# A mixture-of-experts block on one core: the first tile loads of the expert stage, the waits of its end, and the way the output is stored

## The chip, the cores and the metric

The kernel runs on one core of one Trainium2 chip. The time is the device time of one execution in microseconds (us); the median of several runs is compared. A profile of one such execution is read beside it: its span runs from the first to the last instruction, and the execution's own time is a little longer. The engines are PE (matrix multiply) with its weight load PEld, DVE (vector), ACT (scalar), POOL (GpSimd) and SP (which here only starts transfers).

## What is computed

The input x is (4, 1024, 256) in float32, which is 4096 tokens of 256 values. Two residual layers follow each other: attention between the 256 features, then a mixture of 16 experts of which each token uses four.

```python
x = x + _layernorm(attention(_layernorm(x)))
t = rms_normed(_layernorm(x)) * norm_w            # per token
vals, idx = top_k(t @ gate_w.T + gate_b, 4)       # four experts of 16
G[token, idx] = softmax(vals)
h = einsum('mh,eoh->emo', t, w1) + b1
act = min(a, 7) * sigmoid(1.702 * min(a, 7)) * (clip(b, -7, 7) + 1)   # a, b: even and odd columns of h
y = einsum('emi,edi->emd', act, w2) + b2
x = x + _layernorm(_layernorm(x) + einsum('me,emd->md', G, y))
```

## The kernel before

Everything is written out by hand: each engine has one program, and semaphores order the engines among each other. There is no scheduler.

**The first part** (to about 220 us) does the attention, chooses the experts, and splits the experts' weights into high and low fp16 halves. For each of 32 token tiles (128 tokens; four batches b of eight tiles j) POOL scatters the tokens' rows with four indirect transfers into a table in DRAM, `expert_rows`, sorted by expert (`scatter`, L548). Each tile's transfers count on a semaphore of its own, `rows_sent[side][j]`.

**The expert stage** runs 79 steps of 256 sorted rows. SP's `load_tile` (L463 to L485) reads two numbers from tables (where the step's rows begin, and which expert's columns hold token number and gate), then starts a transposing load of the rows into one of four buffers, a small load of the token numbers and gates (`marks`), and at every fourth step a load of biases. Ahead of the first load, `all_sent` waits for all scatters. Per step PE does 24 matmuls (`first`, L1060) and, two steps later, 12 (`second`, L1073); DVE and ACT form the activation; ACT scales the result by the gates; POOL adds the two result tiles of a step to `result_sums` in DRAM by indirect accumulating transfers (`send`, L569). A send of step s also waits until the sends of step s-2 have landed. ACT turns X into the residual, tile by tile, inside the steps (L800).

Because PE has nothing to do until the first tile is there, it runs dummy matmuls first (`keep_busy`, L1005): 26 at the program's start, 12 (`WARM_STAGE`) before the stage, 20 (`WARM_END`) before the end's sums.

**The end** works on ten units of two or four token tiles (2, 2, six of 4, 2, 2). SP waits for all sends, then loads the two halves of the sums of each unit (`of_tiles`, L508). PE turns the gates, forms the bias product of a tile (`biases_of`, L1116) and adds the two loaded sums to it in PSUM with identity matmuls (L1125, L1126). A PSUM bank is used again for every eighth tile, so `biases_of(n)` waits until ACT has scaled tile n-8. DVE takes statistics of each tile (L1516), combines them (L1519, L1521), ACT forms the reciprocal deviation (L598, L603), DVE the offset (L1526), and ACT scales the unit's tiles (L834). DVE then adds the residual X (`finish`, L1505), and SP stores the unit to `out` (L511):

```python
for u, unit in enumerate(UNITS):
    for i, n in enumerate(unit):
        dve.wait_ge(ffn_summed, n + 1)
        last = dve.bn_stats(stats[:, i, :], sum_of(n))
    ...
    if u:
        finish(u - 1)
    dve.wait_ge(end_rstd_ready, u + 1)
    dve.scalar_tensor_tensor(out=end_bias[:, r, of], ...).then_inc(ffn_scale_ready, 1)
```

Of the kernel before, what the change touches and what calls it, by code (L numbers as in the profile page):

```python
# [5 lines left out]
ALU = mybir.AluOpType  # L6
# [47 lines left out]
def moe_block(nc, x, wq, wk, wv, wo, norm_w, gate_w, gate_b, w1, b1, w2, b2, out):  # L54
# [24 lines left out]
    WARM_START, WARM_STAGE, WARM_END = 26, 12, 20  # L79
# [22 lines left out]
    with ExitStack() as ctx:  # L102
# [3 lines left out]
        def sem(name):  # L106
            return ctx.enter_context(nc.semaphore(name))
# [105 lines left out]

        def of_tiles(i, unit):
            return got[:, i, unit[0] * D:(unit[-1] + 1) * D]
# [123 lines left out]
        finished = sem("finished")  # L339
# [41 lines left out]
        def _(sp):  # L381
# [83 lines left out]
            def load_tile(m, c):  # L465
                s = m * RING + c
                if not live(s):
                    return
                at = sp.value_load(step_row[0:1, bass.ds(s, 1)], min_val=0, max_val=ROW_MAX)
                at_mark = sp.value_load(step_mark[0:1, bass.ds(s, 1)], min_val=0, max_val=2 * (E - 1))  # L470
                own = rows[bass.ds(at, T), D:ROW][:, bass.ds(at_mark, 2)].rearrange("(h p) d -> p h d", p=P)
                if isinstance(s, int) and s == 0:
                    all_sent()

                wait(sp, h_done, 2 * (s - DATA + 1))
                sp.dma_start_transpose(uT2[:, c % DATA], rows[bass.ds(at, T), 0:D].bitcast(F16)
                                       ).then_inc(tile_loaded[c % DATA], 16)

                wait(sp, result_sent[c], 32 * m)
                sp.dma_start(marks[:, c], own).then_inc(marks_loaded[c], 16)  # L480

                if c % (RING // 2) == 0:

                    wait(sp, b_ready, s - RING // 2)
                    sp.dma_start(bias_ring[:, c:c + RING // 2, :],  # L485
                                 step_biases[:, bass.ds(s, RING // 2), :]).then_inc(bias_loaded[c // (RING // 2)], 16)

            sp.wait_ge(w_low, 3 * E)
            for c in range(RING):
                load_tile(0, c)  # L490
# [6 lines left out]

            for c in range(RING):
                sp.wait_ge(result_sent[c], 32 * sends_of(c))

            def in_dram(of, unit):

                b, j = divmod(unit[0], TB)
                return of[b * P:(b + 1) * P, j * D:(j + len(unit)) * D]
# [11 lines left out]
        def _(pool):  # L516
# [65 lines left out]
            for c in range(RING):  # L582
                send(ROUNDS - 1, c)

# [265 lines left out]
        def _(pe):  # L850
# [194 lines left out]
            pe.wait_ge(rows_sent[(B - 1) % 2][TB - 1], 16 * TOP * len(range((B - 1) % 2, B, 2)))  # L1045
# [57 lines left out]
            for b in range(B):  # L1103
# [5 lines left out]
                last.then_inc(gates_turned, 1)  # L1109
            pe.wait_ge(b2_ready, 1)  # L1110
# [21 lines left out]
        def _(dve):  # L1132
# [368 lines left out]
            def finish(u):  # L1501

                unit = UNITS[u]
                dve.wait_ge(scaled, unit[-1] + 1)
                dve.tensor_tensor(of_tiles(0, unit), of_tiles(1, unit), X[:, unit[0] * D:(unit[-1] + 1) * D],  # L1505
                                  ALU.add).then_inc(finished, 1)

            for c in range(RING):
                dve.wait_ge(result_sent[c], 32 * sends_of(c))
            dve.wait_ge(residual_ready, N // P)  # L1510
            for u, unit in enumerate(UNITS):
                r, of = u % 2, slice(0, len(unit))
                for i, n in enumerate(unit):
                    dve.wait_ge(ffn_summed, n + 1)
                    apart(dve)
                    last = dve.bn_stats(stats[:, i, :], sum_of(n))  # L1516
# [6 lines left out]
                if u:  # L1523
                    finish(u - 1)
# [3 lines left out]
            finish(len(UNITS) - 1)  # L1528
# [22 lines left out]
```

## Time and profile before

| | |
|---|---|
| median of 3 runs | 600.1 us (599.91 to 602.74) |
| the profiled execution: its own time | 600.63 us |
| its span | 598.8 us |
| PE busy | 527.0 us (88% of the span), 3993 instructions |
| DVE busy | 459.1 us (77%) |
| POOL busy | 383.1 us (64%) |
| ACT busy | 311.9 us (52%) |
| mean granted clock of PE | 0.921 of full speed |
| moved by DMA | 101.20 MB, mean 169 GB/s |

The two times of the profiled execution differ by 1.8 us, which lie before the first and after the last instruction. A timeline row gives the start, the duration, the engine, the line, the operation and what it writes and reads; in square brackets stands how long the engine was idle before it, and what ended that. PEclk is the granted share of PE's full clock; "share" of a DMA queue is the time that its packets took, as a share of 16 DMA engines over the stretch.

### The profile page before, as it was taken

The numbers are of one execution on the slowest core, as the hardware profiler recorded it, in microseconds if no ns is written. First come the engines' busy times: TensorE is split into PE (matmuls) and PEld (weight loads), VectorE is DVE, ScalarE is ACT, GpSimd is POOL, SyncE is SP. The second block draws the span as 40 slices with busy tenths as digits, with TensorE's granted clock in tenths as the row PEclk, the third lists the DMA queues.
The fourth block names the chain that finished last, engine by engine and source line by source line (L and its number), as shares of the span: only waits on it lengthen the run. The fifth ranks groups of instructions, "written<-read, shape, count | busy, mean of one in ns | idle before, by whom it ended". The sixth has DMA issues, their size and how long they took to land.

```text
span 598.8 us, 15097 instructions
## 1 busy us (share of the span) xinstructions
PE 527.0 (88%) x3993; PEld 449.8 (75%) x3994; DVE 459.1 (77%) x1177; ACT 311.9 (52%) x716; POOL 383.1 (64%) x304
## 2 busy tenths in 40 slices
PE   8998988979275539999999999999999999995993
PEld 4786977958154327888888888888888888883772
DVE  6348796874863316999999999999999999986475
ACT  1455554747253322555556656656565565554344
POOL 1002777777777750878888878888878878875000
PEclk9999999999555558999999999999999999997998
DMA  7942463655599954989898999898999899911973
GB/s 271 370 160 83 148 262 115 196 214 166 193 326 343 345 199 75 130 128 119 119 137 121 140 124 142 125 135 119 128 131 125 127 127 138 126 11 39 386 280 140
DMA packets 162549, 101.20 MB, mean 169 GB/s; under 512 B 118833, under 2 KB 148929, under 8 KB 162001
## 3 DMA queue, kind: packets, MB, share of 16 engines
q1 hardware_dynamic: 133616, 65.06, 44.2%
q0 software_dynamic: 28896, 35.70, 31.5%
q8 instruction: 18, 0.29, 0.2%
q14 instruction: 19, 0.15, 0.1%
HBM read 26.57 MB, written 57.18 MB: 140 GB/s over the span
## 4 chain that ended last, share of the span: by engine, by line
PE 65%; DVE 12%; POOL 10%; issue 5%; ACT 3%; DMA 2%; SPq 1%; DVEq 0%; ACTq 0%; POOLq 0%
PE bank L1060 34%; PE bank L1073 17%; POOL expert_rows L548 10%; PE bank L855 6%; PE bank L1126 2%; PE bank L1125 2%; DVE X L1206 2%; PE bank L978 1%; PE bank L867 1%; DVE stats L1149 1%; PE bank L1005 1%; DVE X L1163 1%; ACT area L589 1%; DMA X<-in_L_attn_x 1%; DVE W L1319 1%
## 5 line engine op out<-in xcount | busy, mean ns | idle before, releaser
L569 POOL DMA_INDIRECT result_sums<-area,marks x158 | 254.9, 1613 | 73.5 <-ACT area L787 42.6
L1060 PE MATMUL bank<-area,W 128*128 128x256 f16 x1896 | 220.2, 273 | 1.2 <-DMA area<-expert_rows 1.2
L1060 PEld LDWEIGHTS bank<-area,W 128*128 x1896 | 185.7, 98 | 23.6 <-issue 2.0
L548 POOL DMA_INDIRECT expert_rows<-area,row_i x128 | 125.6, 981 | 91.7 <-DVE area L1304 54.8
L1073 PE MATMUL bank<-W,area 128*128 x948 | 116.4, 273 | 1.2 <-ACT area L787 1.2
L1073 PEld LDWEIGHTS bank<-W,area 128*128 128x128 f16 x948 | 92.6, 98 | 12.5 <-issue 1.8
L787 ACT ACTIVATE area<-bank,marks 128x256 f32<-128x256 f32 x158 | 74.7, 473 | 49.4 <-PE bank L1073 47.4
L1436 DVE TENSOR_SCALAR bank<-bank,bias_ring 128x256 f32<-128x256 f32 x158 | 69.8, 488 | 29.7 <-PE bank L1060 28.7
L589 ACT ACTIVATE area<-area 128x512 f16<-128x512 f32 x79 | 49.7, 630 | 60.7 <-DVE area L1456 57.0
L1436 DVE TENSOR_SCALAR area<-bank,bias_ring 128x256 f32<-128x256 f32 x158 | 68.6, 475 | 0.4 <-PE bank L1060 0.4
L777 ACT ACTIVATE bank<-bank 128x512 f32<-128x512 f32 x79 | 46.0, 582 | 31.2 <-DVE bank L1436 31.2
L905 PE MATMUL bank<-ident,raw 128*128 128x128 f32 x192 | 40.6, 372 | 20.7 <-DMA raw<-in_L_ffn_w 11.7
L1456 DVE SCALAR_TENSOR_TENSOR area<-area,bank 128x512 f32<-128x512 f32 x79 | 54.2, 686 | 2.8
L1453 DVE SCALAR_TENSOR_TENSOR area<-area,bank 128x512 f32<-128x512 f32 x79 | 54.2, 686 | 2.7
L1444 DVE TENSOR_TENSOR area<-area 128x512 f16<-128x512 f32 x79 | 53.8, 681 | 0.7 <-ACT area L589 0.7
L905 PEld LDWEIGHTS bank<-ident,raw 128*128 128x128 f32 x192 | 30.7, 192 | 28.6 <-DMA raw<-in_L_ffn_w 15.1
L589 ACT ACTIVATE area<-bank 128x512 f32<-128x512 f32 (+1 forms) x37 | 19.2, 554 | 41.0 <-PE bank L855 23.9
L1319 DVE SCALAR_TENSOR_TENSOR W<-bank,norm_scaled,W 128x512 f16<-128x512 f32 x32 | 23.6, 745 | 16.9 <-ACT W L662 16.2
L662 ACT ACTIVATE W<-bank,norm_scaled 128x512 f16<-128x512 f32 x32 | 21.6, 688 | 22.4 <-PE bank L905 22.3
L867 PE MATMUL bank<-X 128*128 128x256 f32 x128 | 28.6, 382 | 0.3 <-DVE X L1163 0.3
L978 PE MATMUL bank<-area 128*128 128x256 f32 x128 | 28.4, 380 | 0.4 <-ACT route L589 0.4
L1005 PE MATMUL bank<-ones 128*128 128x512 bf16 x58 | 19.8, 519 | 8.8 <-DMA expert_rows<-area,row_i 7.0
(176 smaller groups left out, 551.7 us busy)
## 6 DMA issues: line engine op xcount, KB each, us to landing
raw<-in_L_ffn_w SPq DMA_DIRECT2D x32, 256.0 KB
W<-result_sums SPq DMA_DIRECT2D x12, 512.0 KB, 9.3
expert_rows<-zero_rows SPq DMA_DIRECT2D x17, 288.0 KB
X<-in_L_attn_x SPq DMA_DIRECT2D x8, 512.0 KB, 8.0
raw<-in_L_ffn_w SPq DMA_DIRECT2D x32, 128.0 KB
result_sums<-zero_rows SPq DMA_DIRECT2D x1, 4096.0 KB, 16.0
result_sums<-X SPq DMA_DIRECT2D x4, 1024.0 KB, 5.1
out<-W SPq DMA_DIRECT2D x6, 512.0 KB, 2.6
```

The lines of the kernel that those rows point to most:

```text
L548: pool.indirect_dma_start(rows, bass.IndirectOffsetOnAxis(ap=row_i[:, side, j * TOP + k:j * TOP + k + 1], axis=0), stage[:, side, j, :], N ...
L569: pool.indirect_dma_start(sums[c % 2], bass.IndirectOffsetOnAxis(ap=marks[:, c, h, 0:1].bitcast(U32), axis=0), y_t[:, c % RESULTS, h, :], ...
L589: return act.activation(to, of, ACT.Copy)
L777: act.activation(sig_t[:, :], a_t[:, :], ACT.Sigmoid, scale=ALPHA / H_SCALE).then_inc(sig_ready, 1)
L787: act.activation(y_t[:, c % RESULTS, h, :], bank[4 + h][:, 0:D], ACT.Copy, scale=marks[:, c % RING, h, 1:2]).then_inc(y_ready, 1)
L905: last = pe.transpose(to[:, c * D + q * P:c * D + (q + 1) * P], of, ident[:, :])
L1060: last = pe.matmul(to, of, uT2[:, c % DATA, 2 * u_part + h, :], start=(n == 1), stop=(n == 3 * C))
L1073: last = pe.matmul(to, act_hl[:, c % 2, C * a_part + h, t * P:(t + 1) * P], W[:, bass.ds(at + (2 * W1PART + w_part * W2PART + h * D), D)], ...
L1436: last = dve.tensor_scalar(to[:, i * T:(i + 1) * T], h[:, i * T:(i + 1) * T], bias_ring[:, slot, C * k + i:C * k + i + 1], most * H_SCALE, ...
L1444: dve.tensor_tensor(act_hl[:, c % 2, C:2 * C].rearrange("p k t -> p (k t)"), b_t[:, c % 2, :], act_hl[:, c % 2, 0:C].rearrange("p k t -> p ...
L1453: dve.scalar_tensor_tensor(out=b_t[:, r, :], in0=b_t[:, r, :], scalar=(1.0 - LIMIT) * H_SCALE, in1=a_t[:, :], op0=ALU.max, op1=ALU.mult).t ...
L1456: dve.scalar_tensor_tensor(out=b_t[:, r, :], in0=b_t[:, r, :], scalar=A_SCALE / H_SCALE ** 2, in1=sig_t[:, :], op0=ALU.mult, op1=ALU.mult) ...
```

## The change

At the stage's start SP first loads the biases of steps 0 to 3, reads the table entries of the first three steps (`AHEAD = 3`) before it waits for the scatters, then starts the three transposing loads one behind the other, and the three small loads behind them. PE's dummy matmuls there grow from 12 to 30 and wait for the scatter of the last tile but one (`TB - 2`) where they waited for the last.

At the end, 8 dummy matmuls are put behind the gate transposes, and the later 20 become 8. DVE waits once for a whole unit's sums before its statistics, where it waited tile by tile. The residual X is stored to `out` by SP (four transfers of 1 MB) after the last tile load; POOL then adds each scaled unit to `out` with an accumulating transfer. DVE's `finish` goes, with its semaphore and SP's stores.

```diff
-    WARM_START, WARM_STAGE, WARM_END = 26, 12, 20
+    WARM_START, WARM_STAGE, WARM_END = 26, 30, 8
+    AHEAD = 3
...
             sp.wait_ge(w_low, 3 * E)
-            for c in range(RING):
+            load_biases(0, 0)
+            places = [addresses(0, c) for c in range(AHEAD)]
+            all_sent()
+            for c in range(AHEAD):
+                load_rows(0, c, places[c][0])
+            for c in range(AHEAD):
+                load_marks(0, c, *places[c])
+            for c in range(AHEAD, RING):
                 load_tile(0, c)
...
+            sp.wait_ge(residual_ready, N // P)
+            for b in range(B):
+                sp.dma_start(out_dram[b * P:(b + 1) * P, :],
+                             X[:, b * TB * D:(b + 1) * TB * D]).then_inc(out_based, 16)
             for c in range(RING):
                 sp.wait_ge(result_sent[c], 32 * sends_of(c))
...
-            for u, unit in enumerate(UNITS):
-                sp.wait_ge(finished, u + 1)
-                sp.dma_start(in_dram(out_dram, unit), of_tiles(0, unit)).then_inc(out_stored, 16)
             sp.wait_ge(out_stored, 16 * len(UNITS))
...
+            pool.wait_ge(out_based, 16 * B)
+            for u, unit in enumerate(UNITS):
+                pool.wait_ge(scaled, unit[-1] + 1)
+                pool.dma_start(in_dram(out_dram, unit), of_tiles(1, unit), accum_op=ALU.add).then_inc(out_stored, 16)
...
-            pe.wait_ge(rows_sent[(B - 1) % 2][TB - 1], 16 * TOP * len(range((B - 1) % 2, B, 2)))
+            pe.wait_ge(rows_sent[(B - 1) % 2][TB - 2], 16 * TOP * len(range((B - 1) % 2, B, 2)))
             keep_busy(WARM_STAGE, bank[6])
...
                 last.then_inc(gates_turned, 1)
+            keep_busy(WARM_END, bank[7])
             pe.wait_ge(b2_ready, 1)
             pe.wait_ge(gates_copied, B)
...
-            dve.wait_ge(residual_ready, N // P)
             for u, unit in enumerate(UNITS):
                 r, of = u % 2, slice(0, len(unit))
                 for i, n in enumerate(unit):
-                    dve.wait_ge(ffn_summed, n + 1)
-                    apart(dve)
+                    if i == 0:
+                        dve.wait_ge(ffn_summed, unit[-1] + 1)
+                        apart(dve)
                     last = dve.bn_stats(stats[:, i, :], sum_of(n))
...
-                if u:
-                    finish(u - 1)
                 dve.wait_ge(end_rstd_ready, u + 1)
```

Three places show how the instructions move; line numbers of the changed kernel are higher by 5 to 27.

SP at the stage's start, before. `step_row` and `step_mark` are the two tables, `rows_sent` the scatters' semaphores.

```order
L469 TENSOR_LOAD step_row [waits pads_written,w_low,step_biases_ready,tables_ready]
L469 ISA x2
L470 TENSOR_LOAD step_mark
L470 ISA x2
L476 ISA [waits rows_sent1_0,rows_sent1_1,rows_sent0_7,rows_sent1_2,rows_sent0_6,rows_sent1_3,rows_sent0_5,rows_sent1_4,rows_sent0_4,rows_sent1_5,rows_sent0_3,rows_sent1_6,rows_sent0_2,rows_sent1_7,rows_sent0_1,rows_sent0_0]
L476 DMA_TRANSPOSE area<-expert_rows 128x4x256
L480 ISA
L480 DMA marks<-expert_rows 128x2x2
L485 DMA bias_ring<-step_biases 128x16
L469 TENSOR_LOAD step_row
```

SP at the same place, with the change, from the table reads of the third step on (those of the first two and the bias load stand ahead of them).

```order
L474 TENSOR_LOAD step_row
L474 ISA x2
L475 TENSOR_LOAD step_mark
L475 ISA x2
L480 ISA [waits rows_sent1_0,rows_sent1_1,rows_sent0_7,rows_sent1_2,rows_sent0_6,rows_sent1_3,rows_sent0_5,rows_sent1_4,rows_sent0_4,rows_sent1_5,rows_sent0_3,rows_sent1_6,rows_sent0_2,rows_sent1_7,rows_sent0_1,rows_sent0_0]
L480 DMA_TRANSPOSE area<-expert_rows 128x4x256
L480 ISA
L480 DMA_TRANSPOSE area<-expert_rows 128x4x256
L480 ISA
L480 DMA_TRANSPOSE area<-expert_rows 128x4x256
L487 ISA
L487 DMA marks<-expert_rows 128x2x2
```

The bias load and the table reads of three steps now stand ahead of the wait for the scatters, and the three transposing loads ahead of the three small loads.

PE between the gate transposes and the first sums, before and with the change. `b2_ready` comes from DVE, `got_loaded0` from the loads of the first unit's sums.

```order
L1107 MATMUL bank<-ident_bf,raw 128x128 x7
L1116 MATMUL bank<-wks,W 128x256 [waits gates_copied,b2_ready]
L1116 MATMUL bank<-wks,W 128x256 x6
L1005 MATMUL bank<-ones 128x512 x20
L1116 MATMUL bank<-wks,W 128x256
L1125 MATMUL bank<-W,ident 128x256 [waits got_loaded0]
```

```order
L1132 MATMUL bank<-ident_bf,raw 128x128 x7
L1030 MATMUL bank<-ones 128x512 x8
L1142 MATMUL bank<-wks,W 128x256 [waits gates_copied,b2_ready]
L1142 MATMUL bank<-wks,W 128x256 x6
L1030 MATMUL bank<-ones 128x512 x8
L1142 MATMUL bank<-wks,W 128x256
L1151 MATMUL bank<-W,ident 128x256 [waits got_loaded0]
```

Eight dummy matmuls now run where PE waited for `b2_ready`, and eight in place of twenty behind the bias products.

DVE on one unit of four tiles in the end, before and with the change.

```order
L1516 BN_STATS stats<-bank 128x6 [waits ffn_summed] x4
L1519 BN_AGGR mv<-stats 128x2 [waits dve_step]
L1519 BN_AGGR mv<-stats 128x2 x3
L1521 SCALAR_TENSOR_TENSOR end_var<-ffn_var,mv 128x4 [waits dve_step]
L1505 TENSOR_TENSOR W<-W,X 128x1024 [waits scaled]
L1526 SCALAR_TENSOR_TENSOR end_bias<-mv,end_rstd 128x4 [waits end_rstd_ready]
```

```order
L1535 BN_STATS stats<-bank 128x6 [waits ffn_summed]
L1535 BN_STATS stats<-bank 128x6 x3
L1538 BN_AGGR mv<-stats 128x2 [waits dve_step]
L1538 BN_AGGR mv<-stats 128x2 x3
L1540 SCALAR_TENSOR_TENSOR end_var<-ffn_var,mv 128x4 [waits dve_step]
L1543 SCALAR_TENSOR_TENSOR end_bias<-mv,end_rstd 128x4 [waits end_rstd_ready]
```

The four waits became one, which stands for the unit's last tile, and the addition of the residual (L1505) left the engine.

## Rows read from the trace of the kernel before

**Rows 1.** The page: the chain of work that ended last, by engine.

```profile
PE 65%; DVE 12%; POOL 10%; issue 5%; ACT 3%; DMA 2%; SPq 1%; DVEq 0%; ACTq 0%; POOLq 0%
```

**Rows 2.** Windows of the stage (stretch, length, busy us and count per engine, PEclk, DMA share, GB/s).

```profile
260.00:300.00 40.00, 40.00 (x369) 35.85 (x368) 37.03 (x73) 24.18 (x46) 32.93 (x22) 1.00 0.90 124
```

**Rows 3.** Timeline of the stage's start.

```profile
214.24 0.97 POOL L548 DMA_INDIRECT expert_rows<-area,row_i  x1 [0.30 <-issue]
...
221.94 5.28 PE L1005 MATMUL bank<-ones 128*128 128x512 bf16 x12 [6.97 <-DMA expert_rows<-area,row_i]
...
221.99 1.35 SPq L476 DMA_TRANSPOSE area<-expert_rows  x1
...
234.03 2.79 PE L1060 MATMUL bank<-area,W 128*128 128x256 f16 x24 [1.19 <-DMA area<-expert_rows]
```

**Rows 4.** The chain in order of time: the third tile's load, from issue to landing.

```profile
229.21 4.69 DMA area<-expert_rows
```

**Rows 5.** Windows in which PE's clock rises (columns as in rows 2).

```profile
227.00:228.00 1.00, 1.00 (x7) 0.73 (x6) 0.00 (x0) 0.00 (x0) 0.00 (x0) 0.56 0.49 89
...
555.00:556.00 1.00, 1.00 (x5) 0.47 (x4) 0.00 (x0) 0.00 (x0) 0.00 (x0) 0.72 1.03 377
```

**Rows 6.** Timeline from the gate transposes to the first sums.

```profile
546.85 1.04 PE L1107 MATMUL bank<-ident_bf,raw 128*128 128x128 bf16 x8 [1.07 <-DVE raw L1487]
...
549.69 1.67 PE L1116 MATMUL bank<-wks,W 128*128 128x256 bf16 x7 [1.80 <-DVE wks L1499]
...
551.15 6.66 PE L1005 MATMUL bank<-ones 128*128 128x512 bf16 x20
...
557.76 0.60 PE L1125 MATMUL bank<-W,ident 128*128 128x256 f32 x2
```

**Rows 7.** DMA issues from 550.4 to 551: count, KB each, us to landing.

```profile
W<-result_sums SPq DMA_DIRECT2D x2, 256.0 KB, 4.0
```

**Rows 8.** Timeline of one round of the end, from the last sum of a unit.

```profile
577.63 0.43 DVE L1516 BATCH_NORM_STATS2 stats<-bank 128x6 f32<-128x256 f32 x1 [0.95 <-PE bank L1126]
...
578.70 1.22 DVE L1505 TENSOR_TENSOR W<-W,X 128x1024 f32<-128x1024 f32 x1
...
579.05 0.21 ACT L603 ACTIVATE end_rstd<-log_var 128x4 f32<-128x4 f32 x1
...
579.83 0.15 DVE L1526 SCALAR_TENSOR_TENSOR end_bias<-mv,end_rstd 128x4 f32<-128x4 f32 x1
579.91 1.08 DVE L1516 BATCH_NORM_STATS2 stats<-bank 128x6 f32<-128x256 f32 x3
...
580.64 0.28 PE L1116 MATMUL bank<-wks,W 128*128 128x256 bf16 x1 [0.24 <-ACT W L834]
...
581.94 0.43 DVE L1516 BATCH_NORM_STATS2 stats<-bank 128x6 f32<-128x256 f32 x1 [0.95 <-PE bank L1126]
```

**Rows 9.** Waits from 549 to 600: us in total, times, longest us.

```profile
PE bank L1116 <- ACT W L834: 1.0, 4, 0.2
```

**Rows 10.** Timeline of the last units: the last unit of four, and the end.

```profile
588.66 1.93 ACT L834 ACTIVATE W<-bank,end_bias,end_rstd 128x256 f32<-128x256 f32 x4 [0.77 <-DVE end_bias L1526]
...
594.93 0.69 DVE L1505 TENSOR_TENSOR W<-W,X 128x512 f32<-128x512 f32 x1 [1.09 <-ACT W L834]
```

**Rows 11.** DMA queues (packets, MB, share): 565 to 575, then 304 to 308, then 300 to 340.

```profile
q1 hardware_dynamic: 1499, 4.06, 103.3%
...
q0 software_dynamic: 288, 0.26, 44.6%
...
q0 software_dynamic: 2880, 2.40, 46.7%
```

**Rows 12.** Scatters' landing (us) from 60 to 64, from 180 to 215; the last send.

```profile
expert_rows<-area,row_i POOLq DMA_INDIRECT x4, 2.5
...
expert_rows<-area,row_i POOLq DMA_INDIRECT x28, 4.7
...
547.49 1.71 POOL L569 DMA_INDIRECT result_sums<-area,marks  x1 [0.30 <-issue]
```

More of the change, by code:

```diff
@@ L212, in moe_block, with in_dram @@
         got = got.rearrange("p (i n) -> p i n", i=2)
+        def in_dram(of, unit):
+            b, j = divmod(unit[0], TB)
+            return of[b * P:(b + 1) * P, j * D:(j + len(unit)) * D]
         def of_tiles(i, unit):
@@ L463, in all_sent, with addresses @@
                         sp.wait_ge(rows_sent[side][j], 16 * TOP * len(range(side, B, 2)))
-            def load_tile(m, c):
+            def addresses(m, c):
                 s = m * RING + c
[L467 to L475, printed above, removed]
+                return (sp.value_load(step_row[0:1, bass.ds(s, 1)], min_val=0, max_val=ROW_MAX),
+                        sp.value_load(step_mark[0:1, bass.ds(s, 1)], min_val=0, max_val=2 * (E - 1)))
@@ L476, in load_tile, with load_rows, load_marks, load_biases @@
+            def load_rows(m, c, at):
+                wait(sp, h_done, 2 * (m * RING + c - DATA + 1))
                 sp.dma_start_transpose(uT2[:, c % DATA], rows[bass.ds(at, T), 0:D].bitcast(F16)
                                        ).then_inc(tile_loaded[c % DATA], 16)
+            def load_marks(m, c, at, at_mark):
                 wait(sp, result_sent[c], 32 * m)
+                own = rows[bass.ds(at, T), D:ROW][:, bass.ds(at_mark, 2)].rearrange("(h p) d -> p h d", p=P)
                 sp.dma_start(marks[:, c], own).then_inc(marks_loaded[c], 16)
+            def load_biases(m, c):
+                s = m * RING + c
+                wait(sp, b_ready, s - RING // 2)
+                sp.dma_start(bias_ring[:, c:c + RING // 2, :],
+                             step_biases[:, bass.ds(s, RING // 2), :]).then_inc(bias_loaded[c // (RING // 2)], 16)
@@ L482, in load_tile @@
+            def load_tile(m, c):
+                if not live(m * RING + c):
+                    return
+                at, at_mark = addresses(m, c)
+                load_rows(m, c, at)
+                load_marks(m, c, at, at_mark)
                 if c % (RING // 2) == 0:
-                    wait(sp, b_ready, s - RING // 2)
-                    sp.dma_start(bias_ring[:, c:c + RING // 2, :],
-                                 step_biases[:, bass.ds(s, RING // 2), :]).then_inc(bias_loaded[c // (RING // 2)], 16)
+                    load_biases(m, c)
```

11 lines of the change are left out of this document (1 added, 10 removed).

## The prediction

> **What bounds the kernel now.** I read the chain of waits first: PE holds 65% of it, DVE 12%, POOL 10% [rows 1]. In the middle of the expert stage PE is busy in all of 40.00 us, 369 matmuls, so a step of 36 takes 3.9 us [rows 2]; the change leaves those steps alone. What it touches are the seams: the start of the stage (214 to 234 us) and the end (from 546 us). I went to the timeline of each and asked what PE waits for.
>
> At the start, PE begins 12 dummy matmuls at 221.94, when the last scatter has landed, in the moment in which SP issues the first transposing load (221.99). The dummies end at 227.2 (221.94 + 5.28). Two steps later PE waits 1.19 us for the third tile, whose step starts at 234.03 [rows 3]. That tile was issued only at 229.21 and took 4.69 us to land [rows 4]. The dummies ran at half clock (1.2 of 2.4 GHz); it rose inside 227 to 228, at about 227.9, 6.0 us after the first of them [rows 5].
>
> At the end, the gate transposes end at 547.9, PE waits 1.80 us for `b2_ready`, does seven bias products, then 20 dummies, which end at 557.8, and only then the first sum [rows 6]. The loads of that sum were issued between 550.4 and 551 and landed 4.0 us later, by 555.0 [rows 7]: for nearly 3 us the dummies alone hold the end. The clock rose inside 555 to 556, at about 555.6, 5.9 us after the first bias product [rows 5, 6].
>
> Then PE goes in rounds, one per unit of four tiles: from the statistics of a unit's last tile (577.63) to those of the next unit's last (581.94) are 4.31 us. Four of these rounds hold a stall of 0.24 us, in which PE waits for ACT's first scaled tile [rows 8, 9]. So a chain sets the pace there: DVE, ACT, DVE, ACT, PE. DVE's addition of the residual (1.22 us) stands inside it: the reciprocal deviation is ready at 579.26, but the offset starts at 579.83, when that addition is over [rows 8].
>
> **Part 1, the stage's start.** The first load keeps its place and lands at about 222.0 + 4.7 = 226.7 [rows 3, 4]. With an issue of 1.35 us each [rows 3] the second and third now follow at about 223.4 and 224.8, and land at 228.1 and 229.5 if they don't hinder each other. PE needs them at 226.7 + 2.6 = 229.3 and at 231.9 (24 matmuls at full clock, 109 ns each: 40.00 us by 369 [rows 2]). So PE waits for neither, and the third step starts at 231.9 instead of 234.03: **-2.1 us**. The small loads and the later tiles are covered by PE's first three steps, 9.1 us.
>
> The dummies must be over by 226.7. They wait for the last tile but one, whose last scatter was issued at 214.24; the last tile's four follow at 0.97 + 0.30 us each [rows 3], so it landed 5.1 us before 221.9, at 216.8. If the clock rises as long after the first dummy as it did before, 14 of the 30 run at 0.44 us (12 took 5.28 us [rows 3]) and 16 at half of that: they end at 226.5. Every us of a later clock costs half a us. Bounds of this part: -2.5 (the earlier clock also shortens the first step) to +2.1 (transposing loads that land only one after the other: 226.7 + 2 x 4.69 = 236.1). I take -2.1, since 256 KB at the 393 GB/s of plain loads (4.06 MB in 10 us at 103% share [rows 11]) are 0.7 of the 4.69 us; the rest is latency, which can overlap.
>
> The rest of the stage keeps its length; all times below are 2.1 us sooner for that.
>
> **Part 2, the store of the residual.** Four transfers, 4.19 MB, are issued behind the last tile load. That load waits for a buffer of four steps before, so the stores start some 16 us ahead of PE's last step and at 393 GB/s take 10.7 us. They can hold up POOL's sends, which use the same DMA engines. A scatter lands in 2.5 us when the engines are idle, and in 4.7 us beside full ones [rows 12]: 2.2 us more. The last send was issued at 547.49 and had landed when SP's loads began, within 3.2 us [rows 7, 12]; beside the stores that would be 5.4 us. A send waits for the one two steps before it, which was issued three sends earlier, 6.0 us at 1.71 + 0.30 each. So I cost this at nothing, with up to +1.5 us if the landing passes 6 us.
>
> **Part 3, the dummies before the end's sums.** The gate transposes end at 545.8. Eight dummies at half clock take 3.5 us, to 549.3 (`b2_ready` comes at 547.6, so the bias products lose 1.7 us); the seven products 1.67 us [rows 6], to 551.0; the clock rises, as before, 5.9 us after the first of this work, at 551.7; two dummies at half clock, six at full: 553.1. The loads land at 552.9. So the first sum moves from 557.76 to 553.2, 4.6 us, of which 2.1 were counted: **-2.5 us**. Bounds: -1.2 (all eight at half clock) to -2.7 (nothing but the loads).
>
> **Part 4, the rounds of the end.** Without the residual's addition the offset starts when the deviation is ready: 579.83 becomes 579.33, -0.50 per round. With one wait for the unit, all four statistics come behind its last sum: where one of 0.43 us stood, four take the 1.08 of three [rows 8] and a third of it more, 1.44: +1.0. So the chain grows by 0.5 us, and PE, whose own path has not changed, stalls 0.73 instead of 0.24. Four rounds did so before [rows 9]; with this chain the round ahead of them stalls too: 4 x 0.49 + 0.73 = **+2.7 us**. Bounds: 0, if PE ends up waiting for something else, to +3.1.
>
> **Part 5, the tail and the accumulating stores.** Before, ACT's last scaling ends at 594.9, DVE adds the residual in 0.69 us behind it [rows 10], and SP's store and the end take the rest: 3.9 us to 598.8. Now POOL issues an accumulating transfer there. No direct transfer of POOL is in the trace. Its issue is bounded by the 0.97 us of a scatter [rows 3] and the 1.71 us of a send [rows 12]. Its flow is bounded by plain loads, 393 GB/s or 10.7 us for all 4.19 MB, and by the sends, 0.26 MB in 44.6% of 4 us, 146 GB/s or 28.8 us [rows 11]. I take 24 us: the operation is that of the sends, but the rows are 2 to 4 KB, not 1 KB. That is 3.0 us for a unit of four, 1.5 for one of two. The last three units are scaled within 4.3 us (590.6 to 594.9 [rows 10]) and need 6 us, so they queue. Behind the last scaling: 0.3 us to POOL, 1.0 issue, 0.4 left of the queue, 1.5 transfer, 1.0 landing, 0.7 to the last row: 4.9 us, **+1.0 us**; 0 to +2.5 short of rival A.
>
> The Trainium skill bears on this transfer twice. Its page Collectives: The Full Stack, section "The bandwidth ceiling: the fold count and why AG ≠ RS ≠ AR", states that an adding transfer reads two sources and so runs at half a copy's rate; an estimate by it, from the loads' row, is 21 us, a queue emptied before the last unit, and a tail of +0.6 in place of +1.0. The rows speak for less than half (146 against 393 GB/s). Its page DMA: Bandwidth & Descriptors, section "Specifications", gives about 1 us to the first byte of a transfer issued by GpSimd and 0.6 us by Sync; an estimate by it would add 0.4 us to the tail.
>
> **The sum.** -2.1 - 2.5 + 2.7 + 1.0 = **-0.9 us**, from the profiled execution's 600.6 to 599.7. The median of the runs is 0.5 us lower, so I predict **599.2 us**. With the parts' nearer bounds this case runs from 596.9 to 601.9.
>
> **The rivals.**
>
> A, slower: the DMA engines become the bound of the end. Loads of 8.39 MB take 21.3 us at 393 GB/s; issued at 548.4, they flow from about 549.7. If the accumulating stores take more than 25 us, both together end behind the chain. At 146 GB/s the last row comes at 549.7 + 21.3 + 28.8 + 1.7 = 601.5, a time of 602.8 against the median; at the 128 GB/s of a longer stretch (2.40 MB in 46.7% of 40 us [rows 11]) the stores take 32.7 us and it is 606.7. For it: those rows. Against it: in them the sends share the engines with transposing loads, and move small rows. I say 604.5.
>
> B, faster: the single wait costs nothing, because four statistics go faster back to back than with a wait each, and the rounds stay at 4.31. Then 599.2 - 2.7 = 596.5. For it: the three in 1.08 us had a wait each [rows 8]. Against it: two of these waits were long satisfied.
>
> C, the start's gain isn't there: the three transposing loads slow each other, or the dummies end late. Then 599.2 + 2.1 = 601.3.
>
> D, slower: the longer stalls let PE's clock fall to half. A round would take some 8 us for 4.8, over five rounds +16: 615. Against it: the stalls are a sixth of a round.
>
> **How the numbers follow.** Forecast 0.53, A 0.20, B 0.17, C 0.06, D 0.04. A change of less than 0.5% (3.0 us, 597.1 to 603.1) can't be told from none. Faster is B and a little of the forecast's lower side: 0.21. Slower is most of A, and D: 0.21. Same: 0.58. The range, 596.0 to 604.0, takes in B, C and half of A.
>
> **What would show it.** Right: the third step follows the second without a stall, at about 231.9; the first sum at about 553; rounds of 4.8 us with one wait on `ffn_summed`; the last scaling 1.9 us sooner than before; POOL's last accumulating transfer the last thing awaited. Wrong: rounds of 4.3 (B), PE waiting for `got_loaded` in the rounds or over 6 us from the last scaling to the end (A), a granted clock of 0.5 after 560 (D).

## The result, and the profile after

The changed kernel takes **607.9 us** (median of 4 runs, 606.76 to 608.39), 1.0116 times the kernel before, with an interval of 1.0093 to 1.014 (ratios, here and below, compare the means of the runs). The forecast was 599.2 us, within 596.0 to 604.0; the kernel is slower by 1.2%, and the time lies above the range. The profiled execution took 607.57 us, its span 605.8 us, 7.0 us more than before. PE's mean granted clock is 0.927 (0.921 before).

The start of the expert stage came out as forecast. Timeline of PE in the changed kernel (columns as in the rows of before):

```profile
217.30 8.11 PE L1030 MATMUL bank<-ones 128*128 128x512 bf16 x30 [2.87 <-DMA expert_rows<-area,row_i]
226.41 8.08 PE L1085 MATMUL bank<-area,W 128*128 128x256 f16 x72 [1.01 <-DMA area<-expert_rows]
234.33 1.47 PE L1098 MATMUL bank<-W,area 128*128 x12
```

Thirty dummies end before the first tile lands, three tiles run as 72 matmuls in a row, and the third step starts at 231.7 (234.33 less its 24 matmuls of 2.62 us in all), not at 234.03 [rows 3].

At the end of the stage stands something that the forecast had at nothing. Timeline of SP's queue and of POOL there:

```profile
519.91 2.95 SPq L524 DMA_DIRECT2D out<-X  x4
...
521.83 1.66 POOL L589 DMA_INDIRECT result_sums<-area,marks  x1 [0.30 <-issue]
524.69 1.55 POOL L589 DMA_INDIRECT result_sums<-area,marks  x1 [1.20 <-DMA result_sums<-area,marks]
...
532.51 1.55 POOL L589 DMA_INDIRECT result_sums<-area,marks  x1 [4.41 <-DMA result_sums<-area,marks]
...
549.27 1.55 POOL L589 DMA_INDIRECT result_sums<-area,marks  x1 [0.30 <-issue]
...
552.12 11.25 SPq L531 DMA_DIRECT2D W<-result_sums  x20
```

Right behind the four stores of the residual, two of POOL's sends wait 1.20 and 4.41 us for an earlier send to land. The one at 532.51 waits for the second send of two steps before, issued at 521.83: that one landed some 10 us after its issue. The last send is issued at 549.27 (547.49 before [rows 12]), and the loads of the end begin at 552.12 (550.50 before).

PE waits for them. Timeline of PE up to the first sums:

```profile
551.09 2.05 PE L1030 MATMUL bank<-ones 128*128 128x512 bf16 x8
552.98 0.27 PE L1142 MATMUL bank<-wks,W 128*128 128x256 bf16 x1
556.22 0.70 PE L1151 MATMUL bank<-W,ident 128*128 128x256 f32 x2 [2.97 <-DMA W<-result_sums]
...
560.93 0.70 PE L1151 MATMUL bank<-W,ident 128*128 128x256 f32 x2 [0.57 <-DMA W<-result_sums]
```

PE is ready at 553.25, where the forecast put it (553.2), and then idles 2.97 us. The first sum comes 1.54 us sooner than before [rows 6], not 4.6.

A round of the end, on DVE:

```profile
579.58 1.42 DVE L1535 BATCH_NORM_STATS2 stats<-bank 128x6 f32<-128x256 f32 x4 [1.95 <-PE bank L1152]
...
582.23 0.16 DVE L1543 SCALAR_TENSOR_TENSOR end_bias<-mv,end_rstd 128x4 f32<-128x4 f32 x1 [0.51 <-ACT end_rstd L628]
584.35 1.43 DVE L1535 BATCH_NORM_STATS2 stats<-bank 128x6 f32<-128x256 f32 x4 [1.95 <-PE bank L1152]
```

and the waits from 540 to the end (us in total, times, longest us):

```profile
PE bank L1142 <- ACT W L859: 3.8, 5, 1.1
```

Rounds take 4.77 us (4.31 before [rows 8]); PE waits five times for ACT's first scaled tile, 3.8 us in all, against 1.0 us in four waits [rows 9].

And the tail, on ACT and POOL, then what the program's last line and the last accumulating store show (instruction, count, durations in ns, first and last start; then us from issue to landing):

```profile
596.43 1.02 ACT L859 ACTIVATE W<-bank,end_bias,end_rstd 128x256 f32<-128x256 f32 x2 [0.23 <-DVE end_bias L1543]
...
597.75 0.86 POOL L608 DMA_DIRECT2D out<-W  x1 [1.14 <-ACT W L859]
```

```profile
L103 POOLq DRAIN  x1: 7861/7861/7861, 597.7 to 597.7; - x1
L103 SPq COMPARE_BRANCH  x1: 38/38/38, 602.8 to 602.8; - x1
```

```profile
DMA to landing us min/median/max: 5.0/5.0/5.0
```

The last scaling ends at 597.45; the last store lands 5.0 us after its issue, at 602.8, which is when SP's wait is over. Then nothing runs but POOL's drain, begun at 597.7 and 7.86 us long: it ends at 605.6, 2.8 us after the landing. From the last scaling to the end are 8.35 us, against 3.9 before.

So the 7.0 us of the span come together like this: first sum -1.54; from there to the scaling of the last unit of four 35.75 us (556.22 to 591.97) where 30.90 stood [rows 6, 10], +4.85 (+1.35 up to the last sum of the first unit of four, +3.05 in the five rounds, +0.45 behind the last sum); from there to the last scaling's end 5.48 in place of 6.24, -0.76, since the residual's addition is no longer between; tail +4.45.

### The profile page after: what moved, and what is told of

The parts are those of the page before. It is cut to its first block, busy times and chain, and to the rows that moved or that the text cites. A ratio compares the mean times of both kernels' runs of the same rounds, so it can differ in the third digit from the quotient of the medians.

```text
span 605.8 us, 15098 instructions
## 1 busy us (share of the span) xinstructions
PE 530.4 (88%) x4007; PEld 451.1 (74%) x4008; DVE 450.6 (74%) x1167; ACT 311.1 (51%) x716; POOL 392.4 (65%) x314
## 4 chain that ended last, share of the span: by engine, by line
PE 60%; POOL 11%; DVE 9%; issue 6%; DMA 4%; SPq 4%; ACT 4%; POOLq 0%; DVEq 0%; ACTq 0%
PE bank L1085 31%; PE bank L1098 15%; POOL expert_rows L568 10%; PE bank L880 6%; PE bank L892 3%; SPq L480 2%; DMA area<-expert_rows 2%; DVE stats L1535 1%; PE bank L1003 1%; DVE stats L1175 1%; DMA W<-result_sums 1%; DVE X L1232 1%; POOL result_sums L589 1%; ACT W L859 1%; DVE X L1189 1%
## 5 line engine op out<-in xcount | busy, mean ns | idle before, releaser
L608 POOL DMA_DIRECT2D out<-W x10 | 8.6, 856 | 39.2 <-ACT W L859 39.2
L892 PE MATMUL bank<-X 128*128 128x256 f32 x128 | 30.3, 397 | 0.8 <-DVE X L1189 0.8
L892 PEld LDWEIGHTS bank<-X 128*128 128x128 f32 x128 | 25.2, 199 | 4.8 <-issue 1.2
```

What stands on the lines that cost most here:

```text
L892: last = pe.matmul(halves(4)[h], tile_x(b, j)[:, h * P:(h + 1) * P], tile_x(b, j), start=(j == 0), stop=(j == TB - 1))
```

## The experiments

Three theories stood behind the difference: the residual's stores hold up the sends (one), the accumulating stores' landing and POOL's drain make the tail (two), the single wait makes the rounds longer (three). Against them stood rival A of the prediction: the DMA engines are the bound of the end. Each ratio below is to the kernel before, run on the same chip in the same batch (median 601.49 us in the batch of the first four, 601.02 for the next four, 600.53 for the last two). Those runs of before spread over 3 to 5 us, so differences under 1 us between medians mean little.

### The stage's start alone

```diff
-    WARM_START, WARM_STAGE, WARM_END = 26, 12, 20
+    WARM_START, WARM_STAGE, WARM_END = 26, 30, 20
+    AHEAD = 3
...
+            load_biases(0, 0)
+            places = [addresses(0, c) for c in range(AHEAD)]
+            all_sent()
+            for c in range(AHEAD):
+                load_rows(0, c, places[c][0])
...
-            pe.wait_ge(rows_sent[(B - 1) % 2][TB - 1], 16 * TOP * len(range((B - 1) % 2, B, 2)))
+            pe.wait_ge(rows_sent[(B - 1) % 2][TB - 2], 16 * TOP * len(range((B - 1) % 2, B, 2)))
```

> The kernel before with the start's part of the change alone: three loads back to back, biases ahead of them, the dummies waiting for the last tile but one. My theory: the third step stands 2.3 us sooner, as in the trace of the change (236.66 to 234.33), the stage keeps its length, and the time falls by 2.1 to 2.3 us, to about 597.9. Rival: the stage gives it back later (its last product stood only 1.9 us sooner in the trace of the change), and the time is that of before, 600.2.

Measured: 600.14 us, ratio 0.998 (0.9963 to 0.9998): 1.2 us, about half of what the start gives PE. In the stage PE stays 1.9 us ahead of before to its last product, but POOL does not. The last send, and SP's first loads behind it:

```profile
546.80 1.55 POOL L588 DMA_INDIRECT result_sums<-area,marks  x1 [0.30 <-issue]
```

```profile
551.22 11.56 SPq L527 DMA_DIRECT2D W<-result_sums  x19
```

The last send is 0.7 us sooner than before (547.49 [rows 12]), and the loads begin 0.7 us later (551.22 against 550.50): they follow the last send by 4.42 us here and by 3.01 before, of which more in the next section. A send takes 1.55 to 1.77 us here and 0.30 to the next, so two of them need 3.7 to 3.9 us of a step of 3.93: POOL has next to no slack, and a stall once met (1.51 us at 251 in this trace) is hard to make up. The first sum is 2.3 us sooner than before (555.45 against 557.76), but PE then waits 0.9 us for the loads of the next two units, and DVE's last addition starts only 0.87 us sooner (594.06 against 594.93). The rival holds in part: the gain on PE is real, and the end gives some of it back, since it begins with POOL's last send and not with PE's last step.

### Without the residual's stores

```diff
-            sp.wait_ge(residual_ready, N // P)
-            for b in range(B):
-                sp.dma_start(out_dram[b * P:(b + 1) * P, :],
-                             X[:, b * TB * D:(b + 1) * TB * D]).then_inc(out_based, 16)
...
-            pool.wait_ge(out_based, 16 * B)
```

> The changed kernel without the four stores of the residual, and without POOL's wait for them; it leaves out the addition of the residual, since the accumulating stores then add to whatever stands in the output. Theory one, that these stores hold up POOL's sends: the two waits of 1.20 and 4.41 us ahead of sends are gone, the last send is issued at about 545.5, the end's loads at 548.4, the first sum stands at 553.2 (PE is ready there) in place of 556.2, and the time is 3.0 to 3.6 us below the change, 604.3 to 604.9. Rival, that the waits come from the earlier stage and not from the stores: they stay, and so does the time, 607.9. Rival for the end, that the accumulating stores meet loads and full DMA engines: the time falls by less than 2 us, since an earlier end only queues more.

Measured: 606.46 us, ratio 1.0075 (1.0054 to 1.0096), against 1.0116 of the change; the span is 604.7 us, 1.1 us shorter. Timeline of POOL's last send, of SP's first loads and of PE's first sum:

```profile
545.63 1.71 POOL L585 DMA_INDIRECT result_sums<-area,marks  x1 [0.30 <-issue]
...
554.52 0.70 PE L1146 MATMUL bank<-W,ident 128*128 128x256 f32 x2 [2.95 <-DMA W<-result_sums]
```

```profile
550.47 12.09 SPq L527 DMA_DIRECT2D W<-result_sums  x19
```

Theory one is borne out for the sends: the waits are gone, and the last send stands where it was expected, 3.64 us sooner. The two other traces with these stores have a long wait as well (5.42 us with a wait for each tile, 3.69 us with the last units by SP), and in the nine without them POOL never waits more than 1.9 us for a send. The wait of 1.20 us alone would prove nothing.

But SP's loads begin only 1.65 us sooner: they follow the last send by 4.84 us, in the changed kernel by 2.85. In this trace a packet of 16 KB, of the DMA queue that the profile names `instruction`, starts at 548.1 and takes 1.1 us, and the send's last packet ends right behind it, at 549.4. All five traces whose loads follow the last send by 3.7 to 4.9 us have such a packet, begun 1.5 to 2.6 us after the send's issue; in the seven with 2.8 to 3.0 us none begins between the send and the loads. No run moved that packet by itself, so this cause is read from the traces and not shown by an experiment. PE's first sums also ran at 1.2 GHz here (granted clock 0.50 from 556 to 558, 1.00 in the changed kernel), which takes back a part of the gain. So the residual's stores cost 3.6 us of POOL's time and, by this run, 1 to 2.5 us of the kernel's.

### The last three units without accumulating stores

```diff
+        BY_SP = 3
...
+            for u in range(len(UNITS) - BY_SP, len(UNITS)):
+                sp.wait_ge(finished, u + 1 - (len(UNITS) - BY_SP))
+                sp.dma_start(in_dram(out_dram, UNITS[u]), of_tiles(0, UNITS[u])).then_inc(ends_stored, 16)
...
-            for u, unit in enumerate(UNITS):
+            for u, unit in enumerate(UNITS[:-BY_SP]):
...
+                if u:
+                    finish(u - 1)
+            finish(len(UNITS) - 1)
```

> The changed kernel, its last three units (eight tiles) taken out of POOL's hands: DVE adds the residual behind the next unit's offset and SP stores them plainly, as before. Theory two, that the accumulating store's landing and POOL's drain behind it make the tail: behind the last scaling stand 0.7 us of DVE and some 3.2 us of store and end, 3.9 as before, in place of 8.35; the drain of POOL ends beside other work; the time is about 4.4 us below the change, 603.4. Rival, that the DMA engines are the bound of the end: the plain stores queue behind the loads and the accumulating stores too, the tail keeps over 6 us, and the time is above 605.5.

Measured: 605.1 us, ratio 1.0071 (1.0043 to 1.0098), a span of 601.9 us. Timeline of the tail, and the program's last line:

```profile
597.19 1.02 ACT L867 ACTIVATE W<-bank,end_bias,end_rstd 128x256 f32<-128x256 f32 x2 [0.23 <-DVE end_bias L1561]
...
598.24 0.69 DVE L1541 TENSOR_TENSOR W<-W,X 128x512 f32<-128x512 f32 x1 [0.48 <-ACT W L867]
```

```profile
L103 POOLq DRAIN  x1: 8000/8000/8000, 589.1 to 589.1; - x1
...
L103 SPq COMPARE_BRANCH  x1: 38/38/38, 601.5 to 601.5; - x1
```

From the last scaling (597.19 + 1.02) to the end are 3.7 us, as theory two expects, and POOL's drain, 8.0 us long, is over at 597.1 beside other work. The rival's 6 us are not there. The kernel gains less than the tail (3.9 us between the two spans, 2.7 by the ratios), since the last scaling now ends 0.76 us later: DVE's additions stand ahead of the last unit's statistics again.

### A wait for each tile

```diff
                 for i, n in enumerate(unit):
-                    if i == 0:
-                        dve.wait_ge(ffn_summed, unit[-1] + 1)
-                        apart(dve)
+                    dve.wait_ge(ffn_summed, n + 1)
+                    apart(dve)
```

> The changed kernel with one wait for each tile ahead of its statistics, as before, in place of one for the unit; nothing else. Theory three, that the single wait lengthens the rounds: they go back to 4.3 us and below (the residual's addition is no longer in the chain, so 3.8 to 4.3), PE's stalls ahead of the biases are gone, and the time falls by 3.0 us, to about 604.8. Rival, that the DMA engines or the loads set the pace of the rounds: they stay at 4.8 us, with PE waiting for the loads, and the time at 607.9.

Measured: 609.22 us (605.61 to 612.09), ratio 1.0105 (1.0051 to 1.0159): no gain that can be told, though the rounds did what theory three said. In the profiled execution, of 611.11 us, two rounds on DVE, and the waits of the end:

```profile
576.83 0.16 DVE L1542 SCALAR_TENSOR_TENSOR end_bias<-mv,end_rstd 128x4 f32<-128x4 f32 x1 [0.51 <-ACT end_rstd L628]
...
580.73 0.16 DVE L1542 SCALAR_TENSOR_TENSOR end_bias<-mv,end_rstd 128x4 f32<-128x4 f32 x1 [0.51 <-ACT end_rstd L628]
```

```profile
PE bank L1151 <- DMA W<-result_sums: 11.4, 3, 6.7
```

A round takes 3.90 us, PE's waits for ACT are gone, and in their place PE waits three times for loads, 11.4 us: 6.7 ahead of the first sum (this run met a longer stall of a send, 5.42 us, and its loads began at 554.19), and 2.66 and 1.97 us late in the rounds. Loads that come late in the rounds are what rival A had described. One run holds two causes here, so the next three take them apart.

### The single wait alone, in the kernel before

```diff
-                    dve.wait_ge(ffn_summed, n + 1)
-                    apart(dve)
+                    if i == 0:
+                        dve.wait_ge(ffn_summed, unit[-1] + 1)
+                        apart(dve)
```

> The kernel before with the single wait of a unit alone; the residual's addition stays inside the chain. Theory three: one statistic of 0.43 us behind the unit's last sum becomes four of 1.43 us, the rounds go from 4.31 to 5.3 us, and five rounds with the one ahead of them make +5 us, a time near 605. Rival, that the changed kernel's rounds were set by its accumulating stores and not by the wait: the rounds stay at 4.3 us and the time at 600.2.

Measured: 606.9 us, ratio 1.0101 (1.0067 to 1.0135), 6 us. One round on DVE:

```profile
581.29 1.43 DVE L1517 BATCH_NORM_STATS2 stats<-bank 128x6 f32<-128x256 f32 x4 [1.95 <-PE bank L1126]
...
583.35 1.22 DVE L1505 TENSOR_TENSOR W<-W,X 128x1024 f32<-128x1024 f32 x1
...
586.60 1.43 DVE L1517 BATCH_NORM_STATS2 stats<-bank 128x6 f32<-128x256 f32 x4 [1.95 <-PE bank L1126]
```

Rounds of 5.31 us, as expected: 4.31, and the 1.0 us by which four statistics behind the last sum are longer than one. The rival is out: the wait does this with no accumulating store in the kernel.

### The end's DMA: accumulating against plain

Both kernels are the changed one with tile waits and without the residual's stores; they differ in one argument. Both leave out the addition of the residual.

```diff
-                pool.dma_start(in_dram(out_dram, unit), of_tiles(1, unit), accum_op=ALU.add).then_inc(out_stored, 16)
+                pool.dma_start(in_dram(out_dram, unit), of_tiles(1, unit)).then_inc(out_stored, 16)
```

> The changed kernel with one wait for each tile and without the stores of the residual; the addition of the residual is left out by that. With tile waits and the stores of the residual, the rounds fell from 4.8 to 3.9 us, but PE then waited 11.4 us for three loads of the end, and the time stayed at 609. Theory, that accumulating stores and loads share the DMA engines and the loads come late behind them: PE again waits for loads, several us in all, and the time is above 604. Rival, that these waits came from the late start of the loads (554.2, behind the sends that the residual's stores held up): with loads issued near 550.5 they are gone, the statistics end 4 to 6 us sooner, and the time is 600 to 602.

> As the run before it (a wait for each tile, no stores of the residual), with POOL's ten transfers as plain stores in place of accumulating ones; the addition of the residual is left out here too. Theory, that the accumulating form is what fills the DMA engines (a packet of 4 KB took 327 ns against 159 ns of a plain one): PE's waits for loads fall to under 1 us in all, the transfer behind the last scaling lands in some 2.5 to 3 us in place of 5, and the time is 4 us or more below the run with accumulating stores. Rival, that any store beside the loads does it: waits and time stay within 1.5 us of it.

Measured: 606.11 us, ratio 1.0099 (1.006 to 1.0138), with accumulating stores; 598.68 us, ratio 0.9965 (0.9945 to 0.9986), with plain ones. PE's waits and the DMA queues from 546 to 606 (packets, MB, share of 16 engines), first accumulating:

```profile
PE bank L1146 <- DMA W<-result_sums: 7.4, 4, 3.1
```

```profile
q0 software_dynamic: 1584, 4.20, 39.1%
q1 hardware_dynamic: 2880, 8.39, 38.5%
```

then plain:

```profile
PE bank L1146 <- DMA W<-result_sums: 3.5, 1, 3.5
```

```profile
q1 hardware_dynamic: 2880, 8.39, 38.7%
q0 software_dynamic: 1328, 4.20, 17.8%
```

The same 4.20 MB take 39.1% of 60 us as accumulating stores, 23.5 us of all 16 engines, and 17.8%, 10.7 us, as plain ones: 2.2 times as much. Beside them stand 23.1 us of loads (38.5%). With loads issued at 550, 46.6 us of DMA work reach to the last units' stores, and PE waits in the rounds (1.40, 0.15 and 2.80 us, beside 3.08 ahead of the first sum). With plain stores, 34 us, there is one wait, of 3.48 us ahead of the first sum, where no store has been issued yet; under 1 us in all had been expected. In the rounds the theory holds, and the first run's rival is out: the late start of the loads was not what kept the time up. Of the 8.6 us between the two spans, 1.8 lie behind the last scaling (6.1 us to the end in place of 7.9).

### POOL's transfer at the end, by itself

```diff
-            for u, unit in enumerate(UNITS):
+            for u, unit in enumerate(UNITS[:-1]):
...
+            pool.wait_ge(finished, len(UNITS))
+            pool.dma_start(out_dram[b * P:(b + 1) * P, j * D:(j + len(UNITS[-1])) * D],
+                           of_tiles(0, UNITS[-1])).then_inc(end_stored, 16)
```

> The kernel before, with the store of the last unit of two tiles issued by POOL as a plain transfer in place of SP's; nothing else. Theory, that POOL's drain at the end of the program waits behind POOL's last transfer, whatever it carries: the drain ends 2.4 to 2.8 us behind the landing, the tail behind the last addition grows by that, and the time is 602.5 to 604 with a landing of about 2.5 us. Rival, that the drain is long only behind accumulating transfers: the time is within 1 us of before.

Measured: 603.84 us, ratio 1.0045 (1.0025 to 1.0066), 2.7 us. The program's last line:

```profile
L102 POOLq DRAIN  x1: 5295/5295/5295, 597.7 to 597.7; - x1
L102 SPq COMPARE_BRANCH  x1: 38/38/38, 600.6 to 600.6; - x1
```

A plain store of 256 KB that POOL issues at 597.75 has landed when SP's wait ends at 600.6; POOL's drain ends at 603.0, 2.4 us later, and the span at 603.6. So POOL's drain has to be paid behind a plain transfer too: 2.4 us here, 2.8 us behind the accumulating one of the changed kernel. In the kernel before, the same drain (8.70 us, from 544.1) lay beside the end's work.

### The end's dummies alone

```diff
-    WARM_START, WARM_STAGE, WARM_END = 26, 12, 20
+    WARM_START, WARM_STAGE, WARM_END = 26, 12, 8
...
                 last.then_inc(gates_turned, 1)
+            keep_busy(WARM_END, bank[7])
```

> The kernel before with the end's dummies alone changed: eight ahead of the biases and eight behind them, in place of twenty behind. Theory: PE is ready for the first sum at about 555.3 in place of 557.76, the loads (issued at 550.5, as before) land at 554.5 to 555, the rest keeps its pace, and the time falls by 2 to 2.5 us, to 598.5. Rival, that sums that begin sooner only wait for later loads, or run at half clock: the statistics of the later tiles stand where they stood, and the time is within 1 us of before.

Measured: 601.73 us, ratio 1.0023 (1.0004 to 1.0042): no gain. Timeline of PE, the first sums of the first three units:

```profile
555.42 0.70 PE L1126 MATMUL bank<-W,ident 128*128 128x256 f32 x2 [1.57 <-DMA W<-result_sums]
...
558.02 0.70 PE L1126 MATMUL bank<-W,ident 128*128 128x256 f32 x2 [0.61 <-DMA W<-result_sums]
...
560.60 0.70 PE L1126 MATMUL bank<-W,ident 128*128 128x256 f32 x2 [0.59 <-DMA W<-result_sums]
```

The first sum stands at 555.42, 2.34 us sooner than before [rows 6], but PE waits 1.2 us more for the next two units' loads, and the last addition of DVE starts at 594.43, only 0.5 us sooner [rows 10]. The rival holds in the main: sums that begin sooner run into the loads. Its other half does not: the granted clock is 1.00 from 551 on. Where the remaining 0.6 us went was not followed.

### The parts that gain, without the stores

The start's part and the dummies are as in the change; the waits for each tile and SP's plain stores are as before. New is only where the addition stands:

```diff
-                if u:
-                    finish(u - 1)
                 dve.wait_ge(end_rstd_ready, u + 1)
                 dve.scalar_tensor_tensor(out=end_bias[:, r, of], in0=mv[:, of, 0], scalar=-1.0, in1=end_rstd[:, r, of],
                                          op0=ALU.mult, op1=ALU.mult).then_inc(ffn_scale_ready, 1)
+                if u:
+                    finish(u - 1)
```

> The kernel before with the start's part, the dummies of the end, waits for each tile as before, plain stores by SP, and the residual's addition of a unit moved behind the next unit's offset on DVE; no accumulating store and no store of the residual in the stage. Theory: no transfer of POOL stands at the end, so neither its landing nor its drain is awaited; the rounds fall to 3.9 to 4.0 us, since nothing but PE's own four tiles sets them; plain stores leave the loads in time; first sum near 554.5; the tail behind the last scaling stays 3.9 us, and the time is 594 to 596. Rival, that the loads are late here as well, since rounds of 3.9 us want 1.5 MB each: PE waits for loads in the rounds and the time is over 597.5.

Measured: **597.61 us** (597.17 to 598.65), ratio 0.9948 (0.9931 to 0.9965): faster than before by 0.5% and than the changed kernel, though 1.6 us above what was expected. The waits of PE from 549 to 600, and two rounds:

```profile
PE bank L1145 <- DMA W<-result_sums: 3.1, 3, 1.7
```

```profile
577.26 0.16 DVE L1544 SCALAR_TENSOR_TENSOR end_bias<-mv,end_rstd 128x4 f32<-128x4 f32 x1 [0.51 <-ACT end_rstd L622]
577.34 1.22 DVE L1525 TENSOR_TENSOR W<-W,X 128x1024 f32<-128x1024 f32 x1
...
581.16 0.16 DVE L1544 SCALAR_TENSOR_TENSOR end_bias<-mv,end_rstd 128x4 f32<-128x4 f32 x1 [0.51 <-ACT end_rstd L622]
```

Rounds of 3.90 us with the addition still on DVE: what cost was that it stood ahead of the offset, not that DVE did it. The waits for loads, 3.1 us, all lie at the first three units and none in the later rounds; so the rival's time came (over 597.5), with its waits in another place. The start alone gave 0.2% and the dummies nothing, so by subtraction most of this gain is the moved addition's; it was not run alone.

## Why the prediction was wrong

The forecast was -0.9 us and the two traces differ by +7.0. Of the 7.9 us between, 3.1 arise at the first sum (-4.6 forecast, -1.54 measured; parts 1 to 3), 1.4 from there to the last scaling (+2.7, +4.09; part 4) and 3.45 in the tail (+1.0, +4.45; part 5).

**Part 1 (-2.1).** On PE it was right: -2.3 at the third step of the changed kernel, and still -1.9 at the stage's last product. Two terms under it were off and did no harm: the dummies began at 217.3, not at 216.8, and the clock rose from 1.2 to 2.4 GHz at 220.3 (granted clock 0.50 before that, 1.00 after), 3.0 us after the first dummy where the 6.0 of before were assumed. What failed is the sentence that all later times are 2.1 us sooner. The end begins with POOL's last send and its landing, and POOL, at 3.7 to 3.9 us of work per step of 3.93, does not follow PE by itself. The start alone gave 1.2 us.

**Part 2 (0, up to +1.5).** This step failed. I let a landing beside full engines be 2.2 us longer than on idle ones [rows 12], 5.4 us in all; beside the four stores one send took some 10 us to land, over the 6 us at which I had seen POOL begin to wait. The stall cost POOL 3.6 us, and the kernel 1 to 2.5 (without these stores).

**Part 3 (-2.5).** PE's own side was forecast to a tenth (553.2), with some luck: the transposes ended at 546.4 where 545.8 was forecast, and the clock rose at 551.4 where 551.7 was. What failed is the loads' side: the first sum came 3 us late in the changed kernel. Without the residual's stores it comes 1.7 us sooner, so that much is part 2's; the rest stays there with the late landing of the last send. And even with loads at their old time (the dummies alone) the second and third unit's loads take back 1.2 of the 2.34 us that the first sum gains. I had checked the cover of the first load only.

**Part 4 (+2.7).** Right in mechanism and size: rounds of 4.77 us where 4.8 was forecast, 2.8 us more of waits on ACT, and 5.31 us where the residual's addition stays. Between the first sum and the last unit of four stand 2.1 us more than these; 0.57 is the second wait for loads, 0.45 lies behind the last sum, where the longer chain is paid once more and the sum had nothing, and the rest, about 1 us, mostly ahead of the first unit of four, I did not take apart.

**Part 5 (+1.0).** It was sized +1.0 and measured +4.45. The flow of the accumulating stores, a choice between 10.7 and 28.8 us, was right: 23.5 us for all (24.5 in the changed kernel), where I took 24. The Trainium skill states that the adding transfers of a ReduceScatter read two sources and so run at half the rate of a copy (Collectives: The Full Stack, "The bandwidth ceiling: the fold count and why AG ≠ RS ≠ AR"). The traces agree in the rate, with 2.2 times a plain store's share for the same bytes; they do not show the reads. Of the tail's terms two failed: the last store landed 5.05 us behind POOL's issue where the sum had 3.9 (issue, rest of the queue, transfer, landing), +1.1; and 0.7 us to the last row became 3.0 with POOL's drain, +2.3. The trace of before had this drain, beside other work, and the sum did not move it to the end together with POOL's transfers. The Trainium skill gives about 1 us to the first byte by GpSimd and 0.6 us by Sync (DMA: Bandwidth & Descriptors, "Specifications"). The traces agree with the 0.4 us between them: the last unit's plain store of 256 KB landed in 2.8 us from POOL and in 2.4 us from SP.

**The rivals.** A (20%): the full DMA engines are there, but they do not set the rounds of the changed kernel, in which PE waits for ACT and not for loads. In it loads and accumulating stores fill 47.5 us of the engines (42.9% and 40.4% of the 57 us from 549), and from the loads' issue at 552.12 to the last landing at 602.8 are 50.7 us. So the DMA engines and the longer rounds are two bounds of nearly one length: shorter rounds alone only expose the loads (tile waits, 609.2), and plain stores in these shorter rounds gain 7.4 us (606.1 to 598.7); plain stores under the single wait were not run. A's sign of over 6 us from the last scaling to the end came (8.35), but from the late landing and POOL's drain. I priced A at 604.5 with 606.7 as its far end, and weighed it down by the small rows of the sends. B is out by the rounds, C by the 72 matmuls in a row. D did not come: in the rounds the clock stays at 2.4 GHz (granted clock 1.00 from 560 to 592).

## What to carry to other kernels

When a gain is read at one seam, follow it to whatever starts the next one: here the end starts with POOL's last send, and PE's lead ended there. Bulk stores that are short in bytes can still hold up a chain of small transfers on the same engines (a send landed after some 10 us here), so look for who waits on a landing before calling a bulk store hidden. And an accumulating store instead of an addition on an idle engine pays three times: over twice the DMA time, a longer landing, and POOL's drain at the very end; moving the addition off the chain, on the same engine, gave the gain without any of them.

## What had not been expected of the hardware

- POOL's drain at the end of the program ends 2.4 to 3 us after the landing of POOL's last transfer, plain or accumulating, and is 5.3 to 9.6 us long in the traces; SP's is 0.013 us. It costs nothing where POOL's last transfer is early.
- On engines that are all but idle, the end's loads follow the last send by 2.8 to 3.0 us in seven traces and by 3.7 to 4.9 us in five. In these five, and in no other, one 16 KB packet of the queue `instruction` starts in between, and the send's last packet ends within 0.1 us of that packet's end. That the one waits for the other is not tested.
- After idling 2.95 us, PE took 1.06 us for two sums in the kernel without the residual's stores; after 2.97 us in the changed kernel it took 0.59: the granted clock was 0.50 (1.2 GHz) from 556 to 558 in the one and 1.00 (2.4 GHz) in the other. Why it fell in the one and not in the other was not tested.
